# Two stacked graph layers on eight cores: a split gate product and another order at the start

## The edit

Four things are changed. The gate's product with c is made from float32r parts for graphs 0 to 2 (ScalarE copies C to `Ch`, VectorE or GpSimd subtracts to `Cl`, and the weights get the same two parts); graph 3 keeps the float32 product. The idle matmuls are 9 in a row at the start and 2, 3 and 2 later (4, 2, 4 and 9 before). The first graph's product is made without the GAT's two columns, which follow in matmuls of their own. The orders of TensorE, VectorE, ScalarE and GpSimd, and the banks, are dealt anew. The paths for graphs in `POST` are empty, as the tuple is.

```diff
+    ZF = (0, 1, 2)
+    POST = ()
...
+        wgch, wgcl, Ch, Cl = [sb(n, [P, FT, F], f32r) for n in ("wgch", "wgcl", "Ch", "Cl")]
...
             def products(t, g, k):
+
                 if t == 0:
                     if g == 0:
+                        pe.wait_ge(w0_in, 16)
+                    if g == 1:
                         pe.wait_ge(wa_made, 1)
                     pe.wait_ge(h_out[g], 1)
                 ps = take(k, ("wh", t, g), wh_out, T * g + t + 1)
+                n = F + 2 if g else F
                 for f in range(FT):
-                    last = pe.matmul(ps[:, 0:F + 2], HT[g % 2][:, f, t * P:(t + 1) * P], w0s[:, f, :], start=(f == 0), stop=(f == FT - 1))
-                last.then_inc(wh_mm, 1)
+                    last = pe.matmul(ps[:, 0:n], HT[g % 2][:, f, t * P:(t + 1) * P], w0s[:, f, 0:n], start=(f == 0), stop=(f == FT - 1))
+                if g:
+                    last.then_inc(wh_mm, 1)
+
+            def first_columns():
+
+                pe.wait_ge(wa_made, 1)
+                for t in range(T):
+                    for f in range(FT):
+                        last = pe.matmul(ring["wh", t, 0][:, F:F + 2], HT[0][:, f, t * P:(t + 1) * P], w0s[:, f, F:F + 2], start=(f == 0), stop=(f == FT - 1))
+                    last.then_inc(wh_mm, 1)
...
+            def gate_c_parts(g):
+                if g == min(ZF):
+                    pe.wait_ge(w_lo[4], 1)
+                pe.wait_ge(c_lo[g], 1)
+                for t in range(T):
+                    s = slice(t * P, (t + 1) * P)
+                    split_products(ring["zt", g, t], [(Ch[:, f, s], Cl[:, f, s], wgch[:, f, :], wgcl[:, f, :]) for f in range(FT)],
+                                   start=False, stop=(t == T - 1)).then_inc(z_mm, 1)
...
-            keep_warm(4, 0); vector_rows(0); keep_warm(2, 1); feature_transposes(0, 1); keep_warm(4, 2)
-            products(0, 0, 2); products(1, 0, 3); feature_transposes(1, 4); sibling_rows(0, 5); products(0, 1, 6)
...
+            keep_warm(9, 0); feature_transposes(0, 0); vector_rows(1); products(0, 0, 2); products(1, 0, 3)
+            first_columns(); feature_transposes(1, 4); keep_warm(2, 5); sibling_rows(0, 5); products(0, 1, 6)
+            feature_transposes(2, 7); products(1, 1, 0); keep_warm(3, 1); sibling_rows(1, 1)
+            feature_transposes(3, 2); keep_warm(2, 3); graph_sum(0, 3); products(0, 2, 4); products(1, 2, 5)
...
+            gate_x(0, 4); c_transposes(1, 3); gate_c_parts(0); scores_t(0, 2, 5, 7, 2, 1); gate_x(1, 6)
...
+            def c_low(g):
+                dve.wait_ge(c_hi[g], 1)
+                if g > min(ZF):
+                    dve.wait_ge(z_mm, upto(g - 1, None))
+                dve.tensor_tensor(Cl[:, :, :], C[g % 2][:, :, :], Ch[:, :, :].bitcast(f32), ALU.subtract).then_inc(c_lo[g], 1)
...
+            def c_high(g):
+                act.wait_ge(c_out, FT * (g + 1))
+                if g > min(ZF):
+                    act.wait_ge(z_mm, upto(g - 1, None))
+                act.activation(Ch[:, :, :], C[g % 2][:, :, :], ACT.Copy).then_inc(c_hi[g], 1)
...
-            key_mask(0); gat_mask(0); key_mask(2); residual(0); gat_weights_norm(1); key_mask(3); residual(1)
-            query_mask(2); query_mask(3); gat_weights_norm(2); residual(2); residual(3); tile_sum(3, 0)
...
+            gat_mask(0); key_mask(0); gat_mask(1); weights(0); gat_mask(2); query_mask(0); key_mask(3); weights(1)
+            query_mask(1); weights(3); gat_weights_norm(2); gat_weights_norm(3); residual(2); residual(3)
```

More of the change, by code:

```diff
@@ L99, in gnn_kernel @@
         wa_made, bg_t, bg_hi, bg_lo = sem("wa_made"), sem("bg_t"), sem("bg_hi"), sem("bg_lo")
-        w_hi, w_lo = sems("w_hi", 4), sems("w_lo", 4)
+        w_hi, w_lo = sems("w_hi", 5), sems("w_lo", 5)
+        c_hi, c_lo = sems("c_hi", GRAPHS), sems("c_lo", GRAPHS)
         ln_bst, ln_mv, ln_log, ln_rstd, ln_xn = [sems(n, 2) for n in ("ln_bst", "ln_mv", "ln_log", "ln_rstd", "ln_xn")]
@@ L111, in gnn_kernel @@
             sem(n) for n in ("s_mm", "s_max", "m_hi", "m_lo", "m_t", "m_out", "st_mm", "p_exp")]
-        p_add = sems("p_add", 2 * GRAPHS)
+        p_add, p_mask = sems("p_add", 2 * GRAPHS), sems("p_mask", GRAPHS)
         pv_mm, r_log, r_inv, c_out = [sem(n) for n in ("pv_mm", "r_log", "r_inv", "c_out")]
@@ L251, in scores_t @@
                 if o == 0:
-                    pe.wait_ge(m1_made[g], 1)
+                    if g not in POST:
+                        pe.wait_ge(m1_made[g], 1)
                     if g == 0:
@@ L256, in scores_t @@
                 ps = [take(ks[r], ("st", HG * o + r, g), p_exp, NH * g + HG * o + r + 1) for r in range(HG)]
-                for r in range(HG):
-                    pe.matmul(ps[r][:, :], identb[:, :], flat(M1[g][:, :, :]), start=True, stop=False)
+                if g not in POST:
+                    for r in range(HG):
+                        pe.matmul(ps[r][:, :], identb[:, :], flat(M1[g][:, :, :]), start=True, stop=False)
                 for r in range(HG):
@@ L261, in scores_t @@
                     pe.matmul(ps[r][:, :], sel[d, o, :], NMT[g % 2][d, :].rearrange("p (a n) -> p a n", a=1).broadcast_to([DK, T, N]),
-                              start=False, stop=False)
+                              start=g in POST, stop=False)
                 for t in range(T):
@@ L273, in weighted @@
                     pe.wait_ge(v_out, g + 1)
-                pe.wait_ge(p_exp, NH * g + HG * (o + 1))
+                if g in POST:
+                    pe.wait_ge(p_mask[g], HG * (o + 1))
+                else:
+                    pe.wait_ge(p_exp, NH * g + HG * (o + 1))
                 ps = take(k, ("pv", o, g), c_out, FT * g + o + 1)
@@ L335, in _ @@
             pe.wait_ge(c_made, 7)
-            keep_warm(4, 0); vector_rows(0); keep_warm(2, 1); feature_transposes(0, 1); keep_warm(4, 2)
-            products(0, 0, 2); products(1, 0, 3); feature_transposes(1, 4); sibling_rows(0, 5); products(0, 1, 6)
-            feature_transposes(2, 7); products(1, 1, 1); products(0, 2, 0); products(1, 2, 2); sibling_rows(1, 3)
-            graph_sum(0, 4); feature_transposes(3, 5); keep_warm(9, 6); sibling_rows(2, 6); bias_rows(7)
-            graph_sum(1, 1); feature_transposes2(0, 3); products(0, 3, 4); products(1, 3, 0); qk_product(0, 0, 2)
@@ new lines, in _ @@
+            feature_transposes(2, 7); products(1, 1, 0); keep_warm(3, 1); sibling_rows(1, 1)
+            feature_transposes(3, 2); keep_warm(2, 3); graph_sum(0, 3); products(0, 2, 4); products(1, 2, 5)
+            graph_sum(1, 6); sibling_rows(2, 0); products(0, 3, 1); feature_transposes2(0, 7); products(1, 3, 2)
+            bias_rows(3); sibling_rows(3, 4); qk_product(1, 0, 5); qk_product(0, 0, 6); feature_transposes2(1, 1)
+            values(0, 2); scores(0, 0, 7, 3, 0, 5); values(1, 6); scores(1, 0, 4, 1, 2, 7); qk_product(1, 1, 3)
@@ new lines, in _ @@
+            qk_product(0, 1, 6); graph_sum(2, 0); scores(0, 1, 5, 4, 3, 1); max_transposes(0, 6); graph_sum(3, 2)
+            scores_t(0, 0, 7, 0, 6, 5); scores(1, 1, 4, 2, 3, 1); feature_transposes2(2, 7)
+            scores_t(1, 0, 0, 6, 5, 4); weighted(0, 0, 7, added=4); qk_product(0, 2, 2); max_transposes(1, 3)
+            qk_product(1, 2, 0); scores_t(0, 1, 6, 1, 5, 4); scores(0, 2, 3, 2, 7, 0); weighted(1, 0, 6, added=4)
+            feature_transposes2(3, 1); scores(1, 2, 3, 5, 4, 2); weighted(0, 1, 7, added=4); qk_product(0, 3, 6)
@@ new lines, in _ @@
+            qk_product(1, 3, 1); scores_t(1, 1, 0, 3, 7, 5); c_transposes(0, 4); values(2, 2); max_transposes(2, 6)
+            values(3, 1); scores(0, 3, 0, 4, 3, 7); weighted(1, 1, 5, added=4); scores(1, 3, 2, 1, 6, 0)
+            gate_x(0, 4); c_transposes(1, 3); gate_c_parts(0); scores_t(0, 2, 5, 7, 2, 1); gate_x(1, 6)
+            max_transposes(3, 4); scores_t(1, 2, 3, 5, 0, 7); weighted(0, 2, 2, added=4); gate_c_parts(1)
+            scores_t(0, 3, 1, 4, 3, 5); weighted(1, 2, 0, added=4); gate_x(2, 2); scores_t(1, 3, 7, 6, 1, 4)
@@ L356, in _ @@
+            gate_c_parts(2); weighted(0, 3, 0, added=4); c_transposes(2, 3); weighted(1, 3, 5, added=4)
+            gate_x(3, 7, 6); c_transposes(3, 1); gate_c(3, 0); gate_c(3, 1)
         @block.vector
@@ L379, in weights @@
                 dve.wait_ge(w_hi[n], 1)
-                hi, lo = ((wqh, wql), (wkh, wkl), (wvh, wvl), (wgh, wgl))[n]
+                hi, lo = ((wqh, wql), (wkh, wkl), (wvh, wvl), (wgh, wgl), (wgch, wgcl))[n]
                 if n < 2:
@@ L386, in weights @@
                 else:
-                    last = dve.tensor_tensor(lo[:, :, :], raw[n][:, :, :], hi[:, :, :].bitcast(f32), ALU.subtract)
+                    last = dve.tensor_tensor(lo[:, :, :], (raw[n] if n < 4 else wgc)[:, :, :], hi[:, :, :].bitcast(f32), ALU.subtract)
                 last.then_inc(w_lo[n], 1)
@@ L399, in key_mask @@
                 dve.wait_ge(adjt_in[g], 16)
```

(96 more changed lines are left out.)

## The computation

```python
h = relu(layernorm(x))
Wh = h @ W
e = leaky((Wh @ a1)[:, :, None] + (Wh @ a2)[:, None, :])
att = softmax(where(adj > 0, e, -9e15), axis=1)
x = x + leaky(att @ Wh)
h = relu(layernorm(x))
q, k, v = h @ Wq.T, h @ Wk.T, h @ Wv.T          # eight heads of 32
att = softmax(where(adj != 0, q @ k.T / sqrt(32), -inf), axis=-1)
c = att @ v
gate = sigmoid(concat([c, h]) @ Wg.T + bg)
x = x + gate * h + (1 - gate) * c
```

## Baseline

| | |
|---|---|
| time, median of 3 runs | 114.13 us (113.96 to 114.8) |
| profiled execution, its time | 114.13 us |
| its span on the slowest core | 112.1 us |
| TensorE busy (matmuls) | 103.3 us, 92% |
| VectorE busy | 75.1 us, 67% |
| ScalarE busy | 63.7 us, 57% |
| GpSimd busy | 39.0 us, 35% |
| chain that ended last | TensorE 85%, ScalarE 9%, issue 2% |

### One profiled run, no edit

The page is one execution under the profiler, slowest core; times in us unless marked ns, Lnnn a source line. Parts: engine busy times, 40 slices in busy tenths (PEclk is TensorE's granted clock), DMA queues, the critical chain, the costliest instruction groups (busy, mean ns, idle before and its releaser), DMA issues.

```text
span 112.1 us, 2494 instructions; the slowest of 8 cores (110.9 to 112.2 us)
## 1 busy us (share of the span) xinstructions
PE 103.3 (92%) x892; PEld 73.2 (65%) x892; DVE 75.1 (67%) x281; ACT 63.7 (57%) x147; POOL 39.0 (35%) x46
## 2 busy tenths in 40 slices
PE   2999999989999999999999999999999999999900
PEld 1257688468996897568657856976966575656800
DVE  2659379697999997767968331969926471446561
ACT  4112699977795273489433559452228865679070
POOL 7009542597961400428000366600007001152600
PEclk9999999999999999999999999999999999999997
DMA  3699989200000000000000000200000020000023
GB/s 78 194 286 292 230 210 314 84 0 3 6 0 0 6 0 0 0 0 0 9 0 0 0 6 0 94 6 0 0 0 6 0 94 0 6 3 0 0 94 97
DMA packets 6158, 5.93 MB, mean 53 GB/s; under 512 B 513, under 2 KB 6145, under 8 KB 6146
## 3 DMA queue, kind: packets, MB, share of 16 engines
q1 hardware_dynamic: 6146, 5.77, 17.7%
HBM read 4.72 MB, written 1.05 MB: 51 GB/s over the span
## 4 chain that ended last, share of the span: by engine, by line
PE 85%; ACT 9%; issue 2%; DVE 1%; POOL 1%; POOLq 0%; DVEq 0%
PE bank L238 8%; PE bank L144 7%; PE bank L278 7%; PE bank L145 7%; PE bank L146 7%; PE bank L258 6%; PE bank L322 6%; PE bank L266 6%; PE bank L178 5%; PE bank L194 5%; PE bank L154 4%; PE bank L261 3%; PE bank L288 3%; PE bank L332 2%; ACT E L602 2%; PE bank L169 2%
## 5 line engine op out<-in xcount | busy, mean ns | idle before, releaser
L737 POOL TENSOR_TENSOR PA<-PT 128x256 f32<-128x256 f32 x17 | 13.0, 780 | 37.4 <-ACT PT L642 37.3
L478 DVE CUSTOM_DVE_ANT_0 SM<-bank,MN 128x256 f32<-128x256 f32 x64 | 22.7, 418 | 1.8 <-PE bank L238 1.8
L642 ACT ACTIVATE PT<-bank 128x512 f32<-128x512 f32 x32 | 17.0, 598 | 11.6 <-PE bank L266 11.6
L733 POOL TENSOR_TENSOR X<-X,HR 128x512 f32<-128x512 f32 x4 | 5.9, 1484 | 14.0 <-ACT HR L616 14.0
L496 DVE TENSOR_TENSOR PA<-PT 128x256 f32<-128x256 f32 x15 | 6.7, 460 | 4.8 <-ACT PT L642 4.5
L178 PE MATMUL bank<-w0s,HT 128*128 128x258 f32 x32 | 9.2, 437 | 0.1
L238 PE MATMUL bank<-KT,QT 32*128 32x256 f32 x128 | 9.2, 400 | 0.0
L724 POOL TENSOR_SCALAR M<-ADJT 128x512 bf16<-128x512 int32 x3 | 6.0, 2003 | 8.6 <-DMA ADJT<-in_adjt 8.5
L154 PE MATMUL bank<-identb 128*128 128x512 bf16 x19 | 6.9, 510 | 2.1 <-POOL identb L693 2.1
L278 PE MATMUL bank<-PT,V 128*32 128x256 f32 x128 | 8.6, 385 | 0.0
L258 PE MATMUL bank<-M,identb 128*128 128x512 bf16 x32 | 8.2, 380 | 0.2 <-ACT PT L642 0.2
(11 more groups left out here) (119 smaller groups left out, 247.3 us busy)
## 6 DMA issues: line engine op xcount, KB each, us to landing
X<-in_x SPq DMA_DIRECT2D x4, 256.0 KB, 5.9
ADJT<-in_adjt SPq DMA_DIRECT2D x4, 256.0 KB, 8.0
ADJ<-in_adj SPq DMA_DIRECT2D x4, 256.0 KB, 8.4
out_dram<-OUT SPq DMA_DIRECT2D x3, 256.0 KB, 2.6
w0s<-in_w SPq DMA_DIRECT2D x1, 256.0 KB, 5.1
raw<-in_wq SPq DMA_DIRECT2D x1, 256.0 KB, 8.4
raw<-in_wk SPq DMA_DIRECT2D x1, 256.0 KB, 9.1
raw<-in_wv SPq DMA_DIRECT2D x1, 256.0 KB, 10.7
```

Source lines behind the costliest of these rows:

```text
L478: last = dve.tensor_tensor_reduce(out=SM[u][:, t, :], in0=ring["s", u, g][:, t * N:(t + 1) * N], in1=MN[g][:, t, :], scale=-1.0, scalar=BI ...
L642: act.activation(flat(PT[u][:, :, :]), ring["st", u, g][:, :], ACT.Exp, scale=SCALE).then_inc(p_exp, 1)
L737: pool.tensor_tensor(PA[u][:, :], PT[u][:, 0, :], PT[u][:, 1, :], ALU.add).then_inc(p_add[FT * g + u // HG], 1)
```

## On the chip

Run time went up by 3.2%.

The changed kernel takes 117.63 us (median of 4 runs, 117.57 to 117.67), the kernel before 114.04 us beside it: a ratio of 1.032, with an interval of 1.030 to 1.034. It is 3.6 us slower, and outside the range I gave. A ratio leaves out executions over 1.5% above the fastest of their kernel; in two experiments these are the executions with a late core, which is just what is studied, so there medians over all executions are told instead.

The account below looks back on a forecast made before the run. TensorE, busy 92% of the span, was taken to bound the kernel. Start 3.3 us plus gate 1.0 gave 4.3 us, less 0.6 kept back for waits: 110.4 us, range 108.7 to 112.9 us.

Parts of the forecast that it names:

- Nine idle matmuls in a row bring the full rate by about 6.5 us: Start: nine idle matmuls, about 4 us, raise TensorE's rate; 3.3 us saved, 0.4 more from the first transposes.
- This time is not lost in a wait: Start: first product no longer waits for VectorE's vectors, so the first softmax can start some 2 us earlier.
- 4.3 I had summed: Whole kernel: 3.3 us from the start plus 1.0 us from the gate, before the reserve.
- kept back 0.6 us: Reserve taken off the summed gain for new short waits, since all four engines' orders are dealt anew.
- The gate gives 0.9 to 1.0 us: Gate's product with c, three graphs: twelve matmuls from parts, 1.4 us a graph for 1.74, where TensorE never idles.
- The narrow columns give back about 0.4 us: First graph's product at the start: the separate matmuls for the narrow columns cost about 0.4 us of the gain.
- The other side I had named: Idle row brings no earlier full rate, GpSimd's key weights come after 27 us: 115.5 us; slower by over 1%, chance 0.08.

## Afterwards

### Why the prediction was wrong

I forecast 110.4 us, 3.7 us faster, and measured 117.63 us against 114.04 us, 3.6 us slower.

**The main cause: in each of the four executions one core of eight is 3 to 4 us late, because it keeps TensorE at 1.2 GHz until about 18 us, and the slowest core is the time.** On seven cores of the profiled execution the clock rose between 5.7 and about 8 us. On the eighth, nine idle matmuls and the transposes ended at 7.0 us before its clock had risen, the vectors' product over a single partition followed (2.00 us for 1.09), and product, narrow columns and idle matmuls ran at the lower rate too. It ends at 115.8 us where the median core ends at 112.2 us. The trace is of one execution; in the other three the spans say the same (115.7 to 115.8 us against 111.9 to 112.8 us). With that product spread over all 128 partitions no core was late in nine of ten executions and the kernel took 115.19 us: 2.4 of the 3.6 us. With the old start put back in the changed kernel (four idle matmuls, the one-partition product, two idle, the transposes, four idle) the late core was gone too (116.33 us), though the first product then starts at 9.4 us on all cores and not at 7.8 to 8.3 us. It is the late rise that costs, and not the one-partition product by itself: three of the seven other cores rose during that product. It is also a matter of chance. The changed kernel had a late core in four of four executions; two variants with the same first microseconds, one with the gate in float32 and one with another operation on GpSimd, had one to four late cores in eight of fourteen.

**"Nine idle matmuls in a row bring the full rate by about 6.5 us": about right for seven cores, wrong for the one that counts.** I read the rise from one core's trace. The other cores' traces of the kernel before were there, and show the first product's eight passes at 2.00 to 3.22 us with the same instructions. These lines are of core 4 and core 2:

```profile
9.35 2.00 PE L178 MATMUL bank<-w0s,HT 128*128 128x258 f32 x8
```

```profile
9.35 3.22 PE L178 MATMUL bank<-w0s,HT 128*128 128x258 f32 x8
```

So the rise comes at another moment on each core. The Trainium skill says so as well (TensorE: Matmul & The Clock Gate, part 1): the activity window is free-running and does not restart with the kernel, so the moment of transition varies. The Trainium skill gives plus or minus 0.5 us for this. The traces agree that it varies, but by more: in one execution of the changed kernel seven cores lie 2 us apart and the eighth rises some 10 us behind them. A start that is tuned to the usual core is paid by the unluckiest of eight.

**"This time is not lost in a wait": wrong, and this is the step that failed on all cores.** On the ordinary core that gained most, TensorE's work fell from 103.3 to 99.9 us, 3.3 us of the 4.3 I had summed, and its waits behind the first grew from 0.8 to 4.0 us. Over the seven ordinary cores the median is 2.5 us less work and 3.1 us more waits. The gain was turned into waits for VectorE and ScalarE, on that core 1.6 us before the last transposes of the first layer, 0.8 us before the first transposes of the second, 0.9 us for exponentials. I had kept back 0.6 us for this. The graph sum of the first graph starts at 18.5 to 19.3 us on the seven cores, where it started at 16.8 to 18.2 us, although TensorE came to the full rate sooner (on one ordinary core at about 7 us for 12). In the changed order the transposes of the fourth graph, and so VectorE's last normalising pass of the first layer, stand before that sum, where they stood behind it; VectorE sets the start, and TensorE's gained time is idle.

**What made VectorE's chain longer** is in part GpSimd. Two pairs of normalising passes took 1.72 and 2.00 us beside GpSimd's subtractions of weight remainders, which VectorE did itself before. With a one-input operation in their place, which leaves these remainders out, they took 1.08 and 1.14 us and the median core ended 0.9 us sooner. The Trainium skill names the place (GPSIMD Engine Reference, 1. Specifications): GpSimd's interfaces to SBUF are shared with VectorE, with contention for VectorE's instructions in a two-port mode or with two inputs from SBUF. The trace agrees that VectorE is held up, with 1.79 for 0.6 us; in which of the two ways, no run shows.

**"The gate gives 0.9 to 1.0 us": right in direction, and in size within what the runs can tell.** With the gate's product in float32 again the median core ended 0.5 us later and a late core 1.1 us later. No loss lies there.

**"The narrow columns give back about 0.4 us": too small.** Eight matmuls of two columns take 0.80 us at the full rate and 1.50 us at the lower: 0.10 and 0.19 us each, a little under half of an idle matmul of 512 columns (0.216 and 0.447 us).

**The other side I had named**, an idle row that does not bring the full rate sooner together with key weights that GpSimd delivers after 27 us, for 115.5 us, did not come in that form: the key weights were done at 25.7 us on an ordinary core. What it said of the idle row was nearer, but for all cores alike and not for one.

**What stays open:** of the 1.2 us left once no core is late, the median core has 0.9 (112.3 against 111.4 us). That is the size of what the median core won with GpSimd's subtractions replaced (111.3 us), but the two edits were not tried together. The rest is a spread between cores; falls of the clock behind the new waits, as in the last section, stand on the slowest of the ordinary cores (113.6 us). Even at 111.3 us the forecast gain is not there, and which of the other steps of the new orders takes it was not tried by itself. Nor does a run show why the late core did not rise in its first product, which kept TensorE busy for 3.71 us.

### What to carry to other kernels

Where a kernel's time is that of the slowest of eight cores, read the start of every core, not of one: idle matmuls meant to raise TensorE's clock must carry the core that rises last. In this kernel a product over one partition behind them left a core at the lower rate, and an idle stretch of 1.67 us lost the full rate again. Before TensorE's work is cut, ask which engine it would wait for there; here a median of 2.5 us of work on the ordinary cores became 3.1 us of waits. When work is moved to GpSimd, look at what VectorE does in the same microseconds.

### What the runs showed of the hardware that I had not expected

- With identical instructions up to 7 us, the clocks of eight cores rose between 5.7 us and about 18 us in one execution. The slowest core was core 1, 4, 7 and 4 in the four executions. The column of granted clock shows 1.00 through all of this first low stretch; only the rates show it (0.447 us for an idle matmul of 512 columns, 1.2 GHz, and 0.216 us, 2.4 GHz).
- Once risen, the clock falls again behind short waits. Core 2 of the changed kernel waits 1.98 and 0.36 us between 15.5 and 18.9 us with a few short matmuls between. The graph sum that follows takes 3.45 us for 1.97, and here the column does show it:

```profile
17.44 0.66 PE L166 MATMUL bank<-ident,XN 128*128 128x128 f32 x4 [1.98 <-DVE XN L478]
17.93 0.59 PE L158 MATMUL bank<-identb 128*128 128x512 bf16 x2
18.89 3.45 PE L211 MATMUL bank<-WH,E 128*128 128x256 f32 x8 [0.36 <-issue]
```

```profile
16.00:20.00 4.00, 2.20 (x10) 0.90 0.65 191
20.00:24.00 4.00, 4.00 (x14) 0.67 0.21 75
```

- The late core has a mean granted clock of 0.992, more than six of the seven others (0.975 to 0.990), so that mean does not find it; its span does.
